# Row maxima reduced into PSUM and into the row's operand, and the accumulator's copy placed after the next block's first rounding

**Trace summary.** One profiled execution on the slowest core, in us unless ns is written; L12 is line 12 of the kernel. 1 busy time (PEld: TensorE's weight loads), 2 busy tenths in 40 slices (PEclk: granted clock), 3 DMA queues, 4 the chain that ended last, 5 costly groups with the idle time before them and its releaser, 6 DMA issues.

```text
span 6475.3 us, 127327 instructions
## 1 busy us (share of the span) xinstructions
PE 5973.0 (92%) x37240; PEld 4654.7 (72%) x37240; DVE 4454.1 (69%) x8574; ACT 3750.1 (58%) x7171; POOL 3029.7 (47%) x3196
## 2 busy tenths in 40 slices
PE   7999989999899998999999999899999999999999
PEld 4668856678566785668866688566886668766688
DVE  7963679636896368964689545896468954599545
ACT  5764467644676446764467643676446764467643
POOL 5770257702576025760267612576026761267512
PEclk9999999999999999999999999999999999999999
DMA  0000000000000000000000000000000000000000
GB/s 27 1 1 1 1 27 1 1 1 1 27 1 1 1 8 20 1 1 1 20 8 1 1 1 15 13 1 1 1 21 7 1 1 1 27 1 1 1 1 13
DMA packets 22912, 42.56 MB, mean 7 GB/s; under 512 B 3965, under 2 KB 5703, under 8 KB 22343
## 3 DMA queue, kind: packets, MB, share of 16 engines
q1 hardware_dynamic: 22343, 35.75, 1.7%
HBM read 18.96 MB, written 16.78 MB: 6 GB/s over the span
## 4 chain that ended last, share of the span: by engine, by line
PE 61%; DVE 22%; issue 11%; ACT 5%; DVEq 1%; DMA 1%; SPq 0%; ACTq 0%; POOL 0%; POOLq 0%
DVE PL L1016 8%; PE bank L526 7%; DVE mx L975 6%; PE bank L419 4%; PE bank L606 4%; PE bank L337 4%; PE bank L635 4%; PE bank L324 4%; PE bank L338 3%; PE bank L367 3%; PE bank L397 3%; DVE mxr L982 2%; PE bank L586 2%; PE bank L596 1%; PE bank L331 1%
## 5 line engine op out<-in xcount | busy, mean ns | idle before, releaser
L1016 DVE TENSOR_TENSOR PL<-bank,PH 128x512 fp32r<-128x512 f32 x2048 | 1388.3, 681 | 200.8 <-ACT PH L778 192.2
L975 DVE TENSOR_REDUCE mx<-bank 128x1 f32<-128x512 f32 x2048 | 1382.1, 680 | 110.5 <-PE bank L324 108.6
L766 ACT ACTIVATE bank<-bank 128x512 f32<-128x512 f32 x2048 | 1205.2, 588 | 209.9 <-PE bank L338 207.4
L778 ACT ACTIVATE PH<-bank 128x512 fp32r<-128x512 f32 x2048 | 1223.1, 597 | 135.0 <-ACT bank L766 10.3
L1315 POOL TENSOR_TENSOR sumA<-sumA,PH 128x512 f32<-128x512 f32 x896 | 1172.5, 1309 | 143.5 <-ACT PH L778 140.4
L1315 POOL TENSOR_TENSOR sumB<-sumB,PH 128x512 f32<-128x512 f32 x768 | 996.1, 1297 | 171.2 <-ACT PH L778 170.8
L337 PE MATMUL bank<-ThH,PhS 128*128 128x512 f32 x2048 | 863.9, 422 | 48.2 <-DVE PL L1016 46.9
L324 PE MATMUL bank<-PhS,ThH 128*128 128x512 f32 x2048 | 851.8, 423 | 60.5 <-DVE PhS L964 31.3
L397 PE MATMUL bank<-PH,gA 128*128 128x512 f32 x2048 | 830.4, 405 | 19.3 <-ACT PH L778 19.3
L367 PE MATMUL bank<-PL,gA 128*65 128x512 f32 x2048 | 832.8, 407 | 1.5 <-DVE PL L1016 1.1
L338 PE MATMUL bank<-ThL,PhA 66*128 66x512 f32 x2048 | 830.8, 406 | 0.0
(11 more groups left out here) (245 smaller groups left out, 11887.8 us busy)
## 6 DMA issues: line engine op xcount, KB each, us to landing
X_sb<-x SPq DMA_DIRECT2D x64, 256.0 KB, 3.8
out<-oo SPq DMA_DIRECT2D x64, 256.0 KB, 2.8
w<-w SPq DMA_DIRECT2D x1, 576.0 KB
w<-w SPq DMA_DIRECT2D x1, 288.0 KB
wkv<-wkv SPq DMA_DIRECT2D x1, 128.0 KB
dnm_sb<-dnm SPq DMA_DIRECT2D x1, 69.0 KB
wlastH_sb<-wlastH SPq DMA_DIRECT2D x1, 65.0 KB
ident_sb<-ident SPq DMA_DIRECT2D x1, 64.0 KB
```

The costliest lines, as they stand in the source:

```text
L766: act.activation(psS[T % NS][:, :], psS[T % NS][:, :], ACT.Exp).then_inc(exp_done, 1)
L778: act.activation(PH[:, T % NPH, :], psS[T % NS][:, :], ACT.Copy).then_inc(ph_done, 1)
L975: v.reduce_max(mx8[:, j % 2, t, k:k + 1], psA[s % 2][:, :], AX.X).then_inc(a_used, 1)
L1016: v.tensor_tensor(PL[:, T % NPL, :], psS[T % NS][:, :], PH[:, T % NPH, :].bitcast(f32), ALU.subtract).then_inc(pl_done, 1)
```

**Old kernel.**

- median of 3 runs: 6517.77 us
- lowest and highest: 6483.99, 6528.78 us
- profiled execution, its own time: 6477.12 us
- its span: 6475.3 us
- mean granted TensorE clock: 0.961
- TensorE matmul busy: 5973.0 us, 92%
- VectorE busy: 4454.1 us, 69%
- ScalarE busy: 3750.1 us, 58%
- GpSimd busy: 3029.7 us, 47%

**Reference program.**

```python
def _L0_conv_ref(x, w_theta, w_phi, w_g, w_last):
    B, C, H, W = x.shape                     # 8, 128, 64, 64
    xf = x.reshape(B, C, H * W)
    theta = jnp.einsum('kc,bcn->bkn', w_theta, xf)   # k = 64
    phi = jnp.einsum('kc,bcn->bkn', w_phi, xf)
    g = jnp.einsum('kc,bcn->bkn', w_g, xf)
    attn = jax.nn.softmax(jnp.einsum('bkn,bkm->bnm', theta, phi), axis=-1)
    y = jnp.einsum('bnm,bkm->bkn', attn, g)
    out = jnp.einsum('ck,bkn->bcn', w_last, y).reshape(B, C, H, W)
    return out + x
```

**Patch.**

`maxima` has two reductions of the same partial maxima in place of one: one writes fp32 into psZ, one writes directly into the high half of mxHL, rounded to fp32r on the way. The low half is their difference, read from psZ and mxHL. The tiles mxn and mxr, the two copies between them and mxHL, and the wait after the subtraction are gone. In the block loop of ScalarE the call of `save_high` for the block before stands after the Copy that writes PH of tile 0, not between the Exp of tile 0 and that Copy.

```diff
--- before.py
+++ after.py
@@ -123,8 +123,6 @@
         rec, at = place("rec", at, [128, 4])
         Zs, at = place("Zs", at, [128, 4, C])
         mx8, at = place("mx8", at, [128, 2, 4, NB])
-        mxn, at = place("mxn", at, [128, 4])
-        mxr, at = place("mxr", at, [128, 4], f32r)
         mxHL, at = place("mxHL", at, [128, 4, 2])
 
 
@@ -764,8 +762,6 @@
                     T = j * MC + i
                     act.wait_ge(s_ready, g * MC + (i + 1))
                     act.activation(psS[T % NS][:, :], psS[T % NS][:, :], ACT.Exp).then_inc(exp_done, 1)
-                    if i == 0 and not is_first(j):
-                        save_high(g - 1, j - 1)
                     if i == ROW_STEP + 1 and not is_last(j):
                         row(g + 1, columns(j + 1))
                     if is_last(j) and i in PAD_STEPS:
@@ -776,6 +772,8 @@
                         act.wait_ge(pvH_done, g * MC + (i - NPH + 2))
                         act.wait_ge(sum_step, g * ADDS + ((old - j) * ADDS + max(added(tile), added(tile + 1))))
                     act.activation(PH[:, T % NPH, :], psS[T % NS][:, :], ACT.Copy).then_inc(ph_done, 1)
+                    if i == 0 and not is_first(j):
+                        save_high(g - 1, j - 1)
                 if is_last(j):
                     save_high(g, j)
 
@@ -977,13 +975,10 @@
 
             def maxima(b, j):
                 v.wait_ge(a_used, b * (NB * MC) + (j + 1) * MC)
-                v.reduce_max(mxn[:, :], mx8[:, j % 2, :, :], AX.X).then_inc(mx_step, 1)
-                v.wait_ge(mx_step, b * (2 * NB) + (2 * j + 1))
-                v.tensor_copy(mxr[:, :], mxn[:, :]).then_inc(mx_step, 1)
-                v.wait_ge(mx_step, b * (2 * NB) + (2 * j + 2))
-                v.tensor_copy(mxHL[:, :, 0], mxr[:, :].bitcast(f32))
-                v.tensor_tensor(mxHL[:, :, 1], mxn[:, :], mxr[:, :].bitcast(f32), ALU.subtract).then_inc(mx_ready, 1)
-                v.wait_ge(mx_ready, b * NB + (j + 1))
+                v.reduce_max(psZ[:, 0:4], mx8[:, j % 2, :, :], AX.X)
+                v.reduce_max(mxHL[:, :, 0].bitcast(f32r), mx8[:, j % 2, :, :], AX.X).then_inc(mx_step, 1)
+                v.wait_ge(mx_step, b * NB + (j + 1))
+                v.tensor_tensor(mxHL[:, :, 1], psZ[:, 0:4], mxHL[:, :, 0], ALU.subtract).then_inc(mx_ready, 1)
 
 
             def padded1(b, k):
```

**Forecast.** The prediction took TensorE and VectorE, at almost the same pace in the 64 attention blocks, to bound the kernel, VectorE's stalls soon stopping TensorE. 125 + 25 + 35 = 185 us off 6518 gave about 6333 us, range 6265 to 6410.

**Outcome.** Faster: a run takes 3.6% less time than it did.

The changed kernel took 6275.4 us (median of 4 runs, 6265.41 to 6284.07) against 6509.73 us (also 4 runs, 6483.99 to 6528.78) for the kernel before. The ratio is 0.9642, with a 95% interval from 0.9603 to 0.9681: 234 us, or 3.6%, faster. The two profiled executions lie closer together, 6477.12 and 6284.07 us: the one of before was faster than all its four timed runs, the one of after the slowest of its four. The gap of 193 us between their spans is what the traces can account for.

A forecast was written before the change was run, and what follows sets the result against it.

The forecast's parts named there:

- The stall: Attention blocks: without both copies VectorE loses about 131 us, TensorE's 133.7 us of waits for the maxima go; 125 us.
- The second reduction: VectorE's maxima, once per attention block: the added reduction gives back about 12 us, 15 if writing PSUM is dearer.
- The clock after the stall: TensorE's matmuls after the stall: some of their slowness (0.63 instead of 0.39 us) goes, 0.4 us a block, 25 us.
- The order of the accumulator's copy: Block boundary: the new block's first subtraction starts during the old block's last products; 0.6 us in 56 blocks, 35 us.
- The way to the other side: Maxima: new reductions wait about 1.8 us each in two places, TensorE's wait stays; about 6490 us, within 1% (chance 0.05).

**Why the prediction was right in direction and short in size.**

The main cause: VectorE's two copies of four elements a row between SBUF tiles had to wait for GpSimd's 1.3 us adds. Where GpSimd added, the cast took 1.2 or 2.4 us; where it was idle, 0.17 us. TensorE's wait for the maxima was 133.7 us in 64 blocks and is 11.1 us in 8 with the copies gone, and behind the long wait its clock fell to half in 43 of 56 blocks. With the maxima made in three steps (reduction, cast, subtraction) the kernel took 6296 us when cast and subtraction read their input from PSUM, and 6431 us when they read it from SBUF; with VectorE's code left alone and GpSimd's adds shortened around the copies it took 6318 us against 6484. The new maxima alone took the kernel from 6492 to 6358 us, and the new place of the accumulator's copy alone to 6399 us; that is the smaller, second cause. The Trainium skill, page "SBUF — State Buffer", section "Who interferes with whom", says that VectorE and GpSimd share a pair of SBUF ports as an exclusive lock held for the whole instruction, that copies and casts between SBUF tiles can take it, that a two-input operation takes part in it when both inputs lie in SBUF, and that a reduction on this chip never does. The traces agree on who waits: the cast ends 0.03 us after an add ends (299.88 and 299.85), a subtraction of two SBUF tiles took 1.18 us in 26 of 64 blocks where an add ran beside it, and the reduction took 185 to 190 ns with GpSimd busy as well as idle. A lock held for one instruction accounts for the 16 of 56 blocks in which the cast waited for one add; in the other 40 it waited through the next add too, and there the measurement is what counts.

The terms, against what the traces show for a block, cut at the row matmuls and at the start of the accumulator's copy (means over the third to eighth block of every image; "maxima alone" and "order alone" are the kernels with only the one or the other part of the change):

| us per block | before | order alone | maxima alone | both |
|---|---|---|---|---|
| row matmuls to accumulator's copy | 7.40 | 6.73 | 6.16 | 6.16 |
| accumulator's copy to next row matmuls | 39.81 | 38.73 | 37.57 | 36.49 |

- *The stall, forecast at 125 us.* With the maxima alone, the stretch that holds TensorE's wait got 39.81 - 37.57 = 2.24 us shorter; in 56 blocks that is 125 us. The mechanism was right. That the size agrees to the microsecond is luck: the forecast had 131 us of VectorE's time and 133.7 us of waits, and gave no step from these to 125. The second reduction, forecast at 12 us, took 11.3 us, VectorE's busy time fell by 134.9 us, and TensorE waits for the maxima only in the first block of an image now.
- *The clock after the stall, forecast at 25 us.* This term was the most mis-sized. The forecast took 0.4 us a block from a few matmuls of 0.63 us. The granted clock stood at 0.5 behind the wait in 43 of 56 blocks; these took 7.64 us in the mean from the row matmuls to the accumulator's copy, the other 13 took 6.18 us. 43 x 1.46 is 63 us. In the three kernels without the wait (the maxima alone, the cast from PSUM, GpSimd kept quiet) and in the changed one the clock is at 0.5 behind the row matmuls in none of the 56 blocks.
- *The order of the accumulator's copy, forecast at 35 us.* The forecast counted ScalarE's 0.6 us alone. With the maxima changed already, the stretch got 37.57 - 36.49 = 1.08 us shorter, 60 us in 56 blocks. The forecast saw that the subtraction of tile 0 can start early, but didn't count that this 0.68 us subtraction then no longer stands between the old block's last product and VectorE's copy of the low accumulator. By the timelines of one boundary VectorE's time and ScalarE's both leave the path behind that product; no run parts the two. TensorE still starts its next product right behind the copy, as forecast, but stands idle for it only 1.3 us in all; its wait of 19.4 us in 56 blocks for the first rounding is gone. Alone, the order gave 93 us (6492 - 6399), as in its one profile the low clock stood behind the wait in 24 blocks fewer (24 x 1.46 is 35 us).
- *The way to the other side, new reductions that wait for PSUM or GpSimd some 1.8 us each.* They didn't: they took 195 and 176 ns.

The terms add up to 125 + 63 + 60 = 248 us, and the attention blocks did get 8 x 30.9 = 247 us shorter in the traces. The forecast sum of 185 us was 62 us short there, and the measured 6275 us lies 58 us below the forecast 6333 us, inside the range of 6265 to 6410 us but 10 us from its lower end. The profiled executions differ by only 193 us, since the layers behind the attention took 8 us an image longer in the profile after. That brought the traces near the forecast for a reason that it didn't have. The medians differ by 234 us.

*What stays open.* In the last layer's first part (L635 to L654 of before) there is, some 302 us behind the last product of an image's attention, a stretch of about 20 us at clock 0.5 that comes in some images and not in others and costs 8 to 9 us. In before, it is not there in the second image, and after it is (stretch; length, busy us by engine in the order PE, PEld, DVE, ACT, POOL; PEclk; DMA share, GB/s):

```profile
1552.00:1571.50 19.50, 18.30 (x150) 17.98 (x149) 6.31 (x14) 3.93 (x9) 0.00 (x0) 1.00 0.01 2
```

```profile
1495.00:1514.50 19.50, 19.50 (x88) 19.06 (x88) 0.69 (x1) 1.37 (x3) 0.00 (x0) 0.50 0.00 1
```

The profiles have it in 2 of 8 images before, in 7 after, 7 with the maxima alone, 2 with the order alone, 8 and 6 with the casts from PSUM and from SBUF, and 5 with GpSimd kept quiet. With one profile of each kernel it can't be said whether a faster attention brings it about. The median of before lies 33 us above its profile (6510 - 6477). The mean granted clock goes with the time in the runs of before: 0.962 in one of 6466 us, 0.961 in the profiled one of 6477 us, 0.950 in one of 6537 us. So the slower ones spent more time at the low clock, but where in the program no trace shows.

**What to carry to other kernels.**

Look at the least, median and largest duration of one small instruction: a copy of four elements that takes 0.17 us at one place and 2.4 us at another is waiting for something, and where its end falls together, block after block, with the end of another engine's instruction, that is what to test first. A small VectorE step between busy GpSimd adds was better fed from PSUM (6296 us against 6431), or written straight in its final form by the reduction, than copied between SBUF tiles. When work behind a barrier is reordered, count what leaves the path on every engine, and when TensorE's waits go, count the slow matmuls behind them as well.

**What the runs showed of the hardware that wasn't expected.**

- The cast of VectorE between two SBUF tiles didn't get its turn when GpSimd's running add ended, but in 40 of 56 blocks only after the next add as well. Why it lets one pass isn't shown.
- A subtraction of 4 elements a row with both inputs in SBUF took 1.18 us in 26 of 64 blocks, where an add of GpSimd ran beside it, 0.16 us in the others, and 162 ns in the mean when one input lay in PSUM.
- The same wait of TensorE of some 2.2 us was followed by half the clock in 43 of 56 blocks before, in 19 with only the accumulator's copy moved and in 15 with both parts but the cast read from SBUF, by one profile of each. Before, the waits ahead of the 43 were 2.19 us in the mean and those ahead of the other 13 were 2.07 us. Such a stretch cost 1.46 us on top of the wait. The waits were there in all three kernels (133.7, 132.9 and 128.2 us in 64). What decides whether the clock falls behind one wasn't tried.
